# Masked keys written by ScalarE from the bank, values copied by ScalarE with the bias added on TensorE

**Trace summary.** One profiled execution on the slowest core, in us unless ns is written; L12 is line 12 of the kernel. 1 busy time (PEld: TensorE's weight loads), 2 busy tenths in 40 slices (PEclk: granted clock), 3 DMA queues, 4 the chain that ended last, 5 costly groups with the idle time before them and its releaser, 6 DMA issues.

```text
span 3782.0 us, 62598 instructions
## 1 busy us (share of the span) xinstructions
PE 2862.5 (76%) x23570; PEld 2099.6 (56%) x23570; DVE 2030.7 (54%) x6834; ACT 1362.7 (36%) x3026; POOL 636.6 (17%) x853
## 2 busy tenths in 40 slices
PE   5887867766676887887887877978978878869452
PEld 2344656534464774755755755746746746648342
DVE  2566333457534246656656656656656656654422
ACT  1333323333463653333333333423423324328210
POOL 1122011233211011111111111111111111110303
PEclk7788988966898997988988988988988989979786
DMA  6201535400463510000000000000000000004343
GB/s 231 103 22 50 168 102 168 133 24 22 126 201 94 180 48 7 2 8 7 3 8 7 3 8 7 3 8 7 2 9 5 4 7 3 2 31 135 94 149 103
DMA packets 146506, 216.98 MB, mean 57 GB/s; under 512 B 20376, under 2 KB 99232, under 8 KB 146080
## 3 DMA queue, kind: packets, MB, share of 16 engines
q1 hardware_dynamic: 133920, 187.79, 15.9%
q0 software_dynamic: 12288, 25.19, 2.1%
HBM read 159.82 MB, written 53.08 MB: 56 GB/s over the span
## 4 chain that ended last, share of the span: by engine, by line
PE 34%; DVE 15%; ACT 8%; issue 3%; DMA 3%; another core or an unknown queue 1%; POOL 1%; SPq 1%; DVEq 0%; ACTq 0%
PE bank L580 5%; PE bank L596 4%; PE bank L368 4%; ACT ex L1103 3%; DVE mx L1548 3%; PE bank L431 3%; DMA qm<-sent 2%; PE bank L374 2%; PE bank L358 2%; PE bank L654 2%; PE bank L435 2%; PE bank L451 1%; DVE qm L1390 1%; PE bank L524 1%; PE bank L584 1%
## 5 line engine op out<-in xcount | busy, mean ns | idle before, releaser
L1103 ACT ACTIVATE ex<-bank 128x512 f32<-128x512 f32 x896 | 485.8, 600 | 713.8 <-PE bank L441 464.1
L1548 DVE TENSOR_REDUCE mx<-bank 128x4 bf16<-128x512 f32 x640 | 409.9, 684 | 109.8 <-PE bank L422 67.3
L927 POOL TENSOR_TENSOR rstd<-vare,power 128x2 f32<-128x2 f32 x192 | 136.0, 708 | 1575.9 <-DVE vare L1354 1575.9
L524 PE MATMUL bank<-qm,expert 128*128 128x128 f32 x1872 | 270.3, 291 | 3.6 <-ACT ex L1103 2.1
L993 POOL TENSOR_TENSOR oT<-oT 128x128 f32<-128x128 f32 x256 | 118.9, 465 | 898.5 <-DVE oT L1660 898.5
L368 PE MATMUL bank<-hT,wproj 128*128 128x256 f32 x736 | 260.5, 454 | 12.2 <-ACT hT L1073 11.3
L596 PE MATMUL bank<-ev,ex 128*128 128x65 f32 x2048 | 266.1, 273 | 0.0
L936 POOL DMA_INDIRECT sent<-tail_tok,pos x192 | 191.6, 998 | 430.2 <-DVE pos L1476 386.2
L596 PEld LDWEIGHTS bank<-ev,ex 128*128 128x128 f32 x2048 | 257.3, 192 | 7.9 <-DVE mx L1548 2.1
L416 PE MATMUL bank<-km,qb 32*128 32x512 bf16 x640 | 150.6, 479 | 139.3 <-DVE mx L1548 50.4
L524 PEld LDWEIGHTS bank<-qm,expert 128*128 128x128 f32 x1872 | 248.0, 206 | 8.8 <-issue 8.4
(11 more groups left out here) (200 smaller groups left out, 5227.1 us busy)
## 6 DMA issues: line engine op xcount, KB each, us to landing
expert<-in_moe SPq DMA_DIRECT2D x78, 578.0 KB
expert<-in_moe SPq DMA_DIRECT2D x78, 512.0 KB
expert<-in_moe SPq DMA_DIRECT2D x78, 384.0 KB
sent<-zeros SPq DMA_DIRECT2D x8, 2560.0 KB, 9.3
qm<-sent SPq DMA_DIRECT2D x234, 64.0 KB
answered<-qm SPq DMA_DIRECT2D x234, 64.0 KB
ctxT<-ctx_kept SPq DMA_DIRECT2D x32, 128.0 KB
wproj<-in_wproj SPq DMA_DIRECT2D x1, 3328.0 KB
```

Of the source, the lines that this page charges most:

```text
L524: mm = nc.tensor.matmul(ps[:, chunk(c)], expert[s][:, t % SLOTS, chunk(c)], t_turned[s][:, t % 2, :], start=True, stop=True)
L1103: give(nc.scalar.activation(ex[s][:, i], ps[:].rearrange("p (i q) -> p i q", i=4), ACT.Exp, scale=SCALE), *key)
L1548: give(nc.vector.tensor_reduce(mx[s][:, b, HB * i:HB * i + HB], ps[:].rearrange("p (i k) -> p i k", i=HB), AX.X, ALU.max), *k, "s", b, i)
```

**Old kernel.**

| what | value |
|---|---|
| median of 3 runs | 3773.35 us (3772.89 to 3775.96) |
| profiled execution | 3783.91 us, span 3782.0 us |
| granted TensorE clock, mean | 0.86 |
| TensorE busy | 2862.5 us, 76% |
| VectorE busy | 2030.7 us, 54% |
| ScalarE busy | 1362.7 us, 36% |
| GpSimd busy | 636.6 us, 17% |

**Reference program.**

```python
def _L0_xattn_ref(q, k, v, Wq, Wk, Wv, Wo, bq, bk, bv, bo):
    qh = _split_heads(q @ Wq.T + bq)          # 16 heads of 8
    kh = _split_heads(k @ Wk.T + bk)
    vh = _split_heads(v @ Wv.T + bv)
    scores = jnp.einsum('bhqd,bhkd->bhqk', qh, kh) / jnp.sqrt(jnp.float32(DK))
    scores = jnp.where(causal, scores, -inf)
    attn = jax.nn.softmax(scores, axis=-1)
    merged = jnp.einsum('bhqk,bhkd->bhqd', attn, vh)   # and heads put together
    return merged @ Wo.T + bo
# L1: the same without the mask. L2: two of them, values with bias, keys and queries without.
# L3: rotated queries and keys, a window of 64 keys, every projection with bias.

x = x + _L0_xattn_ref(_layernorm(x), ctx_1024, ctx_1024, ...)
x = x + _L0_ffn_ref(_layernorm(x), ...)
...
```

**Modification.** In the plain attentions ScalarE writes the four masked copies of the keys itself, straight from the bank, behind `kf`: `in * band + bias`, where the bias is a column that is already masked (new columns for L0 and L1; L2 has none). VectorE's `split_keys` goes, and with it TensorE's wait for `keys_ready`; the scores wait for the queries' bank as before. In all five attentions the values' bias goes in as a second matmul per sequence, a row of ones by the row of biases, accumulated in the bank, and ScalarE copies the bank to `vaug`, where VectorE added the bias before. The rotated L3 keeps `split_keys` on VectorE.

```diff
@@ TensorE
+                def values(k, value, src):
+
+                    ps = open_bank("g", *k, "v")
+                    for b in range(NB):
+                        nc.tensor.matmul(ps[:, seq(b)], src[:, seq(b)], W(value), start=True, stop=False)
+                        mm = nc.tensor.matmul(ps[:, seq(b)], ones[:], rows[0:1, ROWS.index(value), :], start=False,
+                                              stop=True)
+                    filled(mm, *k, "v")
+
                 def keys_values(k, key, value, rot=False):
                     project(k, "k", (key, ctxT[s]), *([(key + "s", ctxT[s])] if rot else []))
-                    by_token(k, "v", W(value), ctxT[s], P)
+                    values(k, value, ctxT[s])
...
                         if b == j == 0:
-                            pe.wait_ge(sem[f"keys_ready{s}"], w.next(f"keys_ready{s}"))
                             if rot:
+                                pe.wait_ge(sem[f"keys_ready{s}"], w.next(f"keys_ready{s}"))
                                 pe.wait_ge(sem[f"queries_ready{s}"], w.next(f"queries_ready{s}"))
                             else:
                                 taken(*k, "q")
...
                     project(k, "q", ("L2q1", hT[s]), ("L2k1", hT[s]))
-                    by_token(k, "v", W("L2v1"), hT[s], P)
+                    values(k, "L2v1", hT[s])
@@ ScalarE
                     ins = shifted(kf[s][:], ps[:, 0:NT], name if bias else None)
                     if rot:
                         ins = shifted(qs[s][:], ps[:, NT:2 * NT], name + "s" if bias else None)
+                    else:
+                        ins = masked_keys(ps[:, 0:NT], name if bias else None)
                     give(ins, *k, "k")
+                    values(k)
+
+                def masked_keys(src, bias):
+                    for h in range(HB):
+                        if bias is None:
+                            ins = nc.scalar.activation(km[s][:, h, :], src, ACT.Copy, scale=band[:, h:h + 1])
+                        else:
+                            ins = nc.scalar.activation(km[s][:, h, :], src, ACT.Identity, bias=col(f"{bias}{h}"),
+                                                       scale=band[:, h:h + 1])
+                    return ins
+
+                def values(k):
+                    ps = take(*k, "v")
+                    give(nc.scalar.activation(vaug[s][:, :, :, 0:D],
+                                              ps[:, 0:NT].rearrange("p (b h d) -> p b h d", b=NB, d=D), ACT.Copy),
+                         *k, "v")
...
                     if keys_too:
                         ins = shifted(kf[s][:], ps[:, NT:2 * NT], None)
+                        ins = masked_keys(ps[:, NT:2 * NT], None)
                     give(ins, *k, "q")
+                    if keys_too:
+                        values(k)
@@ VectorE
-                def values(k, v):
-                    ps = take(*k, "v")
-                    give(nc.vector.tensor_tensor(
-                        vaug[s][:, :, :, 0:D], ps[:, 0:NT].rearrange("p (b h d) -> p b h d", b=NB, d=D),
-                        row(v).rearrange("p b (h d) -> p b h d", d=D), ALU.add), *k, "v")
...
                     k = (s, i, "L0")
-                    values(k, "L0v")
                     yield "kv"
                     turned(x)
                     if tail is not None:
                         tail_turned(tail)
-                    taken(*k, "k")
-                    split_keys()
```

More of the change, by code:

```diff
@@ L98 @@
     + ["weights_in", "ffn_weights_in", "consts_set", "bias_made", "bias_in", "dve_step"]
-CONSTS = 26
+CONSTS = 27
 PROJ = ["L0q", "L0k", "L0v", "L0o", "L1q", "L1k", "L1v", "L1o", "L2q1", "L2k1", "L2v1", "L2q2", "L2k2",
@@ L103 @@
 COLS = ["L0q", "L0k", "L1q", "L1k", "L3q", "L3qs", "L3k", "L3ks"] + [f"E{m}{p}" for p in range(HP) for m in "qk"] \
-    + [f"f1{c}" for c in range(CH)]
+    + [f"f1{c}" for c in range(CH)] + [f"{n}{i}" for n in ("L0k", "L1k") for i in range(HB)]
 ROWS = ["L0v", "L0o", "L1v", "L1o", "L2v1", "L2v2", "L3v", "L3o", "g1", "be1", "g2", "be2", "g3", "be3",
@@ L218, in build @@
         pad = sb("pad", [P, 1])
+        ones = sb("ones", [1, P])
         x_tok = two("x_tok", [P, HALF, P])
@@ L918, in _ @@
                 pool.memset(shift[s][:], 0.0).then_inc(sem["consts_set"], 1)
+            pool.memset(ones[:], 1.0).then_inc(sem["consts_set"], 1)
             pool.memset(power[:], -0.5).then_inc(sem["consts_set"], 1)
@@ L1726, in stream @@
                         norm(x)
-                    values(k, "L1v")
                     if i == 0:
@@ L1753, in stream @@
                     yield "turns"
-                    values(k, "L2v1")
-                    taken(*k, "q")
-                    split_keys()
                     yield "q"
@@ L1762, in stream @@
                     k = (s, i, "L2b")
-                    values(k, "L2v2")
                     yield "kv"
                     turned(hh, gain=row("g1"), shift=row("be1"))
-                    taken(*k, "k")
-                    split_keys()
                     yield "turn"
@@ L1795, in stream @@
                     k = (s, i, "L3")
-                    values(k, "L3v")
                     taken(*k, "k")
@@ L1850, in laid_out @@
         col[f"f1{c}"] = f["L2_xattn_bf1"][c * P:(c + 1) * P]
+    in_band = np.arange(P)[:, None] % 32 // D == np.arange(HB)[None, :]
+    for n in ("L0k", "L1k"):
+        for h in range(HB):
+            col[f"{n}{h}"] = np.where(in_band[:, h], col[n], 0.0).astype(np.float32)
     row = {"L0v": f["L0_xattn_bv"], "L0o": f["L0_xattn_bo"], "L1v": f["L1_xattn_bv"], "L1o": f["L1_xattn_bo"],
@@ L1891, in laid_out @@
     a["vbias"] = np.where(own[:, None, :], pairs(f["L2_ffn_vb"]).T[:, :, None], 0.0).astype(np.float32)
-    a["band"] = (np.arange(P)[:, None] % 32 // D == np.arange(HB)[None, :]).astype(np.float32)
+    a["band"] = in_band.astype(np.float32)
     a["tri"] = (np.arange(NE)[None, :] < np.arange(NE)[:, None]).astype(np.float32)
```

**Outcome.** Change in run time: +0.53%.

The changed kernel takes 3799.35 us (median; 3791.92 to 3810.21) against 3779.88 us for the kernel before on the same chips: ratio 1.0053, 95% interval 1.0039 to 1.0067. That is 0.5% slower, about 20 us. Part of that lies behind the last attentions, where the instructions are the same: 225.6 us in this trace, 227.3 us in that of the kernel before, up to 235.0 us in those of the experiments.

What follows compares the result with a forecast made beforehand. No engine was taken as the bound alone; work was priced by each engine's share on the chain of waits. The terms -30 - 36 + 31 + 22 gave -13 us, so 3760 us, range 3715 to 3805.

Steps and rivals of the forecast that it cites:

- VectorE's relief: VectorE loses key products in 64 attentions and 80 value additions, 107 us; at 28% on the chain of waits, 30 us gained.
- half of VectorE's wait for the values' bank: VectorE idled 71.6 us there, holding up the layer norm TensorE transposes next; half counted as gain, 36 us.
- ScalarE's added work: Key writes in 64 attentions and 80 value copies add 141 us to ScalarE; at 22% on the chain, 31 us lost.
- TensorE's added matmuls: Two bias matmuls in each attention, priced at 0.61 us together, add 49 us; at 45% on the chain, 22 us lost.
- The strongest way to the other side: ScalarE's 2.3 us write block delays TensorE about a microsecond in half of 80 attentions, values' wait not won: 3810 us.
- layer 2 would neither gain nor lose: In layer 2, where TensorE is busiest, about no gain was expected.
- the gain would lie in the first two layers: The gain should lie in the first two layers, where TensorE waits on VectorE's layer norm.

**Why the prediction was wrong.**

The prediction was 13 us faster, 3760 us. It was the sum of four terms: VectorE's relief at its share of the chain of waits (-30 us), half of VectorE's wait for the values' bank (-36), ScalarE's added work (+31) and TensorE's added matmuls (+22). The kernel became about 20 us slower (3799.35 against 3779.88 us, ratio 1.0053, 95% interval 1.0039 to 1.0067).

**The main cause** is the values' bias on TensorE, in layer 0. With all of the change but the bias matmuls the kernel took 3776.5 us (0.9983, 0.9966 to 0.9999), so they cost 0.70%, 26 us. With them left out in layer 0 alone, 16 of 80 attentions, the kernel took 3771.5 us (0.9987, 0.9971 to 1.0003), so almost all of the 26 us lies there; the other 64 attentions have 0.04% of it, uncertain by about 0.2%. Made twice, they cost 0.70% again (3826.6 us, 1.0123), but of that second set only about half lies in layer 0: in the profiles 14.2 us of 29.7 up to the last attentions.

**VectorE's relief: the step that failed most.** It was priced with the part of VectorE's busy time that lies on the chain of waits, 28%, 20 us for the keys' 73 us. With VectorE's key masks left out altogether, and no engine doing them instead, the kernel took 3781.6 us (1.0011, 0.9996 to 1.0025): no gain, where 20 us would be a ratio of 0.9947. An average share of the chain says who was last in the waits that ended last, not what a given piece of an engine's work is worth. Part of the freed time became waiting: VectorE's wait for the first scores ahead of the row maxima rose from 67.3 to 84.0 us with the masks left out, and to 110.3 us with the whole change.

**The wait for the values' bank: credited 36 us, worth none.** VectorE did idle 71.6 us in front of the value bias, and TensorE did wait for the layer norm behind it. But the kernel with both moves off VectorE and no bias matmuls took 3776.5 us (0.9983), and the one with the keys alone moved, which keeps that wait (71.1 us in its trace), 3776.1 us (0.9984). TensorE's wait for the layer norm (`h_tok`), by its two lines:

```profile
PE bank L358 <- DVE h_tok L1360: 114.1, 55, 14.2
...
PE bank L358 <- DVE h_tok L1365: 107.3, 32, 4.8
```

These are the lines of the kernel before. With both moves and no bias matmuls they read:

```profile
PE bank L359 <- DVE h_tok L1390: 113.9, 53, 14.2
PE bank L359 <- DVE h_tok L1395: 113.8, 32, 4.5
```

The forecast was that TensorE's wait for the layer norm would shrink; it is 227.7 us in these two lines against 221.4. VectorE's wait in front of the values had only stood in for others: without it, its wait for the first scores is 99.5 us (67.3 before) and the one for the bank of layer 2's feed-forward part 58.7 us (9.4 before).

**ScalarE: +31 us forecast, no loss measured.** With the key writes alone moved to ScalarE the kernel took 3776.1 us (0.9984, 0.9967 to 1.0002), no slower than with no key writes at all (3781.6 us, 1.0011 on another chip). The strongest way to the other side that the prediction named, a 2.3 us block on ScalarE in front of the next rows and exponentials, was not it. Its 3810 us doesn't come out of its own terms either: 40 us more and 36 us not won make 3836, or 3805 if the 40 take the place of the 31 for ScalarE. The durations were nearly right in sum (141 us forecast, ScalarE's busy time rose by 128): one write takes 569 ns with scale and bias and 480 with the scale alone, more than the 475 and 384 that were used, but four in a row of the longer took 1.92 us, as they overlap. The Trainium skill (ScalarE: Activation LUTs, What ACT_TABLE_LOAD costs) says that an activation takes about 93 ns more for each operand that is a pointer to a column, and that successive ones overlap by about as much. The trace agrees in the first, with 384, 480 and 569 ns for none, one and two; four of 569 ns in 1.92 us overlap by 120 ns each, somewhat more than that.

**TensorE: +22 us forecast, 26 measured, by two errors that met.** That the two are close is luck. The matmuls were priced at 0.61 us an attention, the time of two value matmuls before. In the trace the group grew from 0.61 to 1.63 us, by 1.02. A 1-row matmul's weight load is hardly shorter (184 ns against 192 for 128 rows). The Trainium skill (TensorE: Matmul & The Clock Gate, LDWEIGHTS (loading the stationary operand)) says that a weight load goes by its columns and not by its rows; the trace agrees by those two numbers. And each change between 128 rows and 1 row costs about 0.2 us: a step from start to start is 0.41 us where the two take turns, and in the kernel with the bias matmuls made twice a 1-row one behind its like added only 0.22. Two matmuls at 0.22 and three changes at 0.2 make the 1.02 us. The Trainium skill (TensorEngine Tiling (Array Packing), Key Properties) says that changing the tiling mode drains TensorE; the trace agrees in that each change of rows costs 0.2 us, but no run here shows whether 128 rows and 1 row are two such modes, or whether a drain is what takes the time. The second error is the place: 1.02 us in 80 attentions would be 82 us, or 37 us at the forecast's 45%, but the loss isn't spread by any average share. In the 1092 us of layers 2 and 3 that were compared, which hold 24 attentions, the matmuls cost nothing, and in layer 0 more than their own time. There the profile with the matmuls is 22.4 us behind the one without them at the end of layer 0's attentions (560.9 against 538.5 us), 1.4 us for each of 16. In a stretch of seven of them the loss was 13.3 us: TensorE's busy time rose by 18.0 us, of which the value and bias matmuls' own is at most 9.8 (4.3 to 14.0, where the two kinds overlap a little), and the granted clock was 0.80 instead of 0.88, so the rest of TensorE's work took longer too. The sum had no term for the clock. In the kernel before it was 0.81 in this stretch, and against that kernel the whole change is 7.5 us longer there (191.9 against 184.4). Why the clock differs between these kernels is open.

**What held.** That layer 2 would neither gain nor lose was right: its stretch is 1092 us in every kernel. That the gain would lie in the first two layers was half right: without the bias matmuls layer 0's attentions end 13.6 us earlier in the profile (538.5 against 552.1 us), but layer 1 shows none (a stretch of nine of its attentions is 311.8 us against 309.2), and the timed runs keep 6 us. Layer 0's gain came with a granted clock of 0.88 in the stretch of seven attentions, against 0.81 before, so it isn't VectorE's time alone.

**What to carry to other kernels.**

Don't price relief of an engine by its average share of the chain of waits: find the stage where its work is what the others wait for, and ask what wait stands right behind the one that you remove. Price work added to TensorE in the stage where TensorE's order is the limit, and by the step from start to start that its own neighbours give: here 0.22 us behind a like matmul and 0.41 where the number of rows changes each time. A bias by a row of ones is no cheap matmul: here it took more of TensorE's time than the value products that it was added to (1.02 us against 0.61 in each attention), while on VectorE it came with the copy from the bank (0.42 us) and cost nothing that the timed runs show.

**What the runs showed of the hardware.**

- The granted TensorE clock went two ways with the same added matmuls: down in layer 0 (0.88 without, 0.80 with, 0.78 with twice as many) and up in layers 2 and 3 (0.89 without, 0.92 with, 0.91 with twice as many), where the stretch stayed at 1092 us with 24 bias groups more. A clock of 0.92 instead of 0.89 over 907 us of busy time is about 30 us in an estimate that takes all of it to scale with the clock (907 x (1 - 0.89/0.92)); that is enough to hold the 24 x 1.02 us. TensorE's idle time in the stretch, 1092 - 907 = 185 us, would hold them too; which of the two did, and what raised the clock, was not isolated.
- An f32 matmul is a pair of instructions. Each takes as long with 1 row as with 128 rows (270 and 272 ns at the least).
- Behind its like such a matmul takes 0.22 us of TensorE's order at a granted clock of 1.00 (2.4 GHz). Each change between 128 rows and 1 row adds about 0.2 us: the weight load then starts together with its matmul and not 0.11 us ahead of it, and the first instruction lasts 372 ns instead of 270.
